# Self attention in a fused decoder kernel: one pair of PSUM banks for the scores, four shared result banks, both halves' exponentials together

## The diff under test

The scores get one tile of two banks in place of two tiles, so the scores of a step wait for all exponentials of the step just before. The two banks that come free go to the shared results, which now take four banks by turns: an operation waits for the read-out of the result four operations earlier. In the list, both halves of the exponentials follow the second carried operation, and the read-out of the third comes behind them. The opening of the next cross attention, which borrows the score banks, gets other banks and waits for them.

```diff
+        self.q_kept = h.count("q_kept")
@@ head_scalar
-            nc.scalar.activation(self.cT[:, :], banks[1][:, 0:GB * S], ACT.Copy).then_inc(self.c_kept.sem, 1)
+            nc.scalar.activation(self.cT[:, :], banks[1][:, 0:GB * S], ACT.Copy)
...
-            nc.scalar.activation(self.bias[:, 2:3], banks[1][:, GB * S + MLP:GB * S + MLP + 1], ACT.Copy)
+            nc.scalar.activation(self.bias[:, 2:3], banks[1][:, GB * S + MLP:GB * S + MLP + 1], ACT.Copy).then_inc(self.c_kept.sem, 1)
@@ self_attention_stage
-        ps_s = [t.ps(f"scores{r}", [P, 2, 512]) for r in range(2)]
+        ps_s = t.ps("scores", [P, 2, 512])
         ps_t = [t.ps(f"turned{e}", [P, 512]) for e in range(2)]
-        bank = [t.ps(f"bank{r}", [P, 512]) for r in range(2)]
+        NBANKS = 4
+        bank = [t.ps(f"bank{r}", [P, 512]) for r in range(NBANKS)]
...
-            behind = (("top", 0), ("exp", 0), ("exp", 1))
+            behind = ((("top", 0),), (("exp", 0), ("exp", 1)))
             for n in range(max(len(ops), len(behind))):
                 if n < len(ops) and 0 <= ops[n][1] < NG:
                     ORDER += [ops[n], read(ops[n])]
                 if later and n < len(behind):
-                    ORDER += [(behind[n][0], x + 2, behind[n][1], 0)]
+                    ORDER += [(kind, x + 2, half, 0) for kind, half in behind[n]]
...
-            r = TURN[source] % 2
-            engine.wait_ge(filled[r].sem, TURN[source] // 2 + 1)
+            r = TURN[source] % NBANKS
+            engine.wait_ge(filled[r].sem, TURN[source] // NBANKS + 1)
...
-        HEAD = (ps_s[1][:, 1, :], ps_s[0][:, 0, :], ps_s[0][:, 1, :], ps_s[1][:, 0, :])
+        HEAD = tuple(ps_s[:, e, :] for e in (0, 1, 1, 0))
...
                         if kind == "head_ctx":
-                            pe.wait_ge(p_ready.sem, 2 * (LAST - 1))
+                            pe.wait_ge(p_ready.sem, 2 * LAST)
                         elif kind == "head_queries":
-                            pe.wait_ge(p_ready.sem, 2 * LAST)
                             pe.wait_ge(xT_ready.sem, 1)
+                        elif kind == "head_values":
+                            pe.wait_ge(next_early.q_kept.sem, 1)
...
                     elif kind == "scores":
-                        if n >= 2:
-                            pe.wait_ge(p_ready.sem, 2 * (n - 1))
+                        if n:
+                            pe.wait_ge(p_ready.sem, 2 * n)
...
```

More of the change, by code:

```diff
@@ L839, in head_scalar @@
             act.wait_ge(self.q_made.sem, 1)
-            nc.scalar.activation(self.q[:, :], banks[3][:, :], ACT.Identity, bias=self.bias[:, 0:1])
+            nc.scalar.activation(self.q[:, :], banks[3][:, :], ACT.Identity, bias=self.bias[:, 0:1]).then_inc(self.q_kept.sem, 1)
     def head_vector(self, dve, nc, kind, banks):
@@ L2010, in self_attention_stage @@
         pn_ready = t.count("pn_ready")
-        filled = [t.count(f"filled{r}") for r in range(2)]
-        freed = [t.count(f"freed{r}") for r in range(2)]
+        filled = [t.count(f"filled{r}") for r in range(NBANKS)]
+        freed = [t.count(f"freed{r}") for r in range(NBANKS)]
         sq_ready = t.count("sq_ready")
@@ L2097, in shared @@
             source = (op[0][:-4],) + op[1:]
-            r = TURN[source] % 2
-            engine.wait_ge(filled[r].sem, TURN[source] // 2 + 1)
+            r = TURN[source] % NBANKS
+            engine.wait_ge(filled[r].sem, TURN[source] // NBANKS + 1)
             return bank[r], freed[r].sem
         def taken(engine, *ops):
-            for r in range(2):
-                counts = [TURN[op] // 2 + 1 for op in ops if TURN[op] % 2 == r]
+            for r in range(NBANKS):
+                counts = [TURN[op] // NBANKS + 1 for op in ops if TURN[op] % NBANKS == r]
                 if counts:
@@ L2126, in _ @@
                     if op in TURN:
-                        r, before = TURN[op] % 2, TURN[op] // 2
+                        r, before = TURN[op] % NBANKS, TURN[op] // NBANKS
                         to = bank[r]
@@ L2155, in _ @@
                                 rows = slice(e * HD, (e + 1) * HD)
-                                last = mm(ps_s[n % 2][:, e, jj * T:(jj + 1) * T], qT[g % 2][rows, c, b * T:(b + 1) * T],
+                                last = mm(ps_s[:, e, jj * T:(jj + 1) * T], qT[g % 2][rows, c, b * T:(b + 1) * T],
                                           kT[g % 2][rows, c, b * T:(b + 1) * T], start=True, stop=True)
@@ L2221, in _ @@
                         for jj in range(HALF):
-                            last = f(probs[n % 2][:, a, jj, :], ps_s[n % 2][:, a, jj * T:(jj + 1) * T], ACT.Exp,
+                            last = f(probs[n % 2][:, a, jj, :], ps_s[:, a, jj * T:(jj + 1) * T], ACT.Exp,
                                      bias=neg[n % 2][:, a, jj:jj + 1], accum_out=z[n % 2][:, a, jj:jj + 1])
@@ L2272, in _ @@
                             dve.wait_ge(p_ready.sem, 2 * (n - 1))
-                        v.tensor_reduce(neg[n % 2][:, :, :], ps_s[n % 2][:, :, :].rearrange("p e (j t) -> p e j t", t=T), AX.X, ALU.max, negate=True).then_inc(neg_ready.sem, 1)
+                        v.tensor_reduce(neg[n % 2][:, :, :], ps_s[:, :, :].rearrange("p e (j t) -> p e j t", t=T), AX.X, ALU.max, negate=True).then_inc(neg_ready.sem, 1)
                     elif kind == "norm":
@@ L2280, in _ @@
                         if n >= 2 and a == 0:
-                            r, at = TURN["attend", n - 2, 0, 0] % 2, TURN["attend", n - 2, 0, 0] // 2
+                            r, at = TURN["attend", n - 2, 0, 0] % NBANKS, TURN["attend", n - 2, 0, 0] // NBANKS
                             dve.wait_ge(filled[r].sem, at + 1)
```

## The computation

```python
def _L1_attn_ref(x, adaptive_scale, Wq, bq, Wk, bk, Wv, bv, Wo, bo, gamma, beta):
    H, HD, D = (16, 64, 128)
    SCALE = HD ** (-0.5)
    B, N, _ = x.shape
    Q = (x @ Wq.T + bq).reshape(B, N, H, HD)
    K = (x @ Wk.T + bk).reshape(B, N, H, HD)
    V = (x @ Wv.T + bv).reshape(B, N, H, HD)
    scores = jnp.einsum('bnhd,bmhd->bhnm', Q, K)
    scores = scores * (SCALE * adaptive_scale)[None, :, None, None]
    w = jax.nn.softmax(scores, axis=-1)
    attn = jnp.einsum('bhnm,bmhd->bnhd', w, V).reshape(B, N, H * HD)
    y = x + (attn @ Wo.T + bo)
    mu = jnp.mean(y, axis=-1, keepdims=True)
    var = jnp.var(y, axis=-1, keepdims=True)
    return (y - mu) / jnp.sqrt(var + EPS) * gamma + beta

x = _layernorm(x + _L1_attn_ref(x, ...))
```

## Where the time went without the edit

| | |
|---|---|
| median of 3 runs | 1846.4 us (1839.13 to 1853.87) |
| the profiled execution | 1854.84 us, span 1853.1 us |
| busy share of the span | TensorE 89%, VectorE 68%, ScalarE 65%, GpSimd 26% |
| scores of the self attention | first at 1114.2 us, last at 1577.0 us |
| exponentials | 512 of 383 ns mean, L2222 |
| maxima of a step | 64 of 1168 to 1225 ns, L2273 |

### One profiled run, no edit

The page is one execution under the profiler, slowest core; times in us unless marked ns, Lnnn a source line. Parts: engine busy times, 40 slices in busy tenths (PEclk is TensorE's granted clock), DMA queues, the critical chain, the costliest instruction groups (busy, mean ns, idle before and its releaser), DMA issues. The chain is left out here.

```text
span 1853.1 us, 28867 instructions
## 1 busy us (share of the span) xinstructions
PE 1646.3 (89%) x10524; PEld 949.1 (51%) x10524; DVE 1260.1 (68%) x1701; ACT 1202.8 (65%) x2569; POOL 481.8 (26%) x402
## 2 busy tenths in 40 slices
PE   5999999999999964888879798999999999789985
PEld 2343444444444422666656535666666566466654
DVE  2778777777777767888815555666666666588854
ACT  3787887787787743788772365555655556377754
POOL 2111011111111134777620002222222222155530
PEclk9999999999999975899995689999999999799977
DMA  3000001000000021000000000000000000000001
GB/s 131 1 12 1 0 7 24 0 0 0 1 0 1 0 48 30 5 6 9 2 2 1 0 1 1 1 1 1 1 1 1 1 1 1 8 8 8 2 1 46
DMA packets 30529, 16.99 MB, mean 9 GB/s; under 512 B 8545, under 2 KB 29246, under 8 KB 30398
## 3 DMA queue, kind: packets, MB, share of 16 engines
q1 hardware_dynamic: 27710, 10.52, 2.3%
q10 hardware_dynamic: 2688, 4.72, 0.7%
HBM read 13.14 MB, written 2.10 MB: 8 GB/s over the span
## 5 line engine op out<-in xcount | busy, mean ns | idle before, releaser
L2247 POOL TENSOR_TENSOR self_probs<-self_probs,self_rz 128x1024 f32<-128x1024 f32 x64 | 121.3, 1895 | 488.9 <-DVE self_rz L2278 488.9
L558 POOL TENSOR_SCALAR gru_decay<-gru_zgate 128x512 f32<-128x512 f32 x96 | 75.2, 783 | 563.1 <-ACT gru_zgate L509 537.1
L2222 ACT ACTIVATE self_probs<-self_scores,self_neg 128x128 f32<-128x128 f32 x512 | 181.4, 383 | 16.8 <-DVE self_neg L2273 16.8
L417 PE MATMUL gru_gate<-gru_xn,gru_whg 128*128 128x512 f32 x384 | 182.2, 597 | 3.5 <-DVE gru_xn L605 3.5
L421 PE MATMUL gru_hid<-gru_xn,gru_whg 128*128 128x512 f32 x384 | 180.4, 592 | 0.0
L429 PE MATMUL gru_out<-gru_y,gru_wo 128*128 128x512 f32 x384 | 178.1, 599 | 0.7 <-DVE gru_y L635 0.6
L1385 ACT ACTIVATE x_pt<-x_turned 77x512 f32<-77x512 f32 x256 | 137.6, 585 | 60.3 <-PE x_turned L1282 59.0
L1282 PE MATMUL x_turned<-const_ident,x_probs 128*77 128x128 f32 x1024 | 147.5, 290 | 20.8 <-POOL x_probs L1434 11.5
L1282 PEld LDWEIGHTS x_turned<-const_ident,x_probs 128*77 128x77 f32 x1024 | 119.6, 154 | 73.2 <-POOL x_probs L1434 25.9
L630 DVE SCALAR_TENSOR_TENSOR gru_ghid<-gru_hid,gru_half_c,gru_sighid 128x512 f32<-128x512 f32 x96 | 71.7, 747 | 107.9 <-ACT gru_sighid L510 107.8
L1491 DVE TENSOR_REDUCE x_m<-x_scores 128x16 f32<-128x1232 f32 x64 | 91.7, 1432 | 49.9 <-PE x_scores L1271 48.6
(11 more groups left out here) (440 smaller groups left out, 3507.7 us busy)
## 6 DMA issues: line engine op xcount, KB each, us to landing
gru_whg<-in_L_attn_Whg ACTq DMA_DIRECT2D x4, 768.0 KB, 9.5
x0e_ctx_in<-in_ctx SPq DMA_DIRECT2D x16, 154.0 KB
gru_xin<-in_x SPq DMA_DIRECT2D x8, 256.0 KB, 2.9
out<-moe_y SPq DMA_DIRECT2D x8, 256.0 KB, 2.2
gru_wo<-in_L_attn_Wo ACTq DMA_DIRECT2D x4, 384.0 KB, 10.6
selfe_raw<-in_L_attn_Wq SPq DMA_DIRECT2D x1, 512.0 KB, 4.5
selfe_raw<-in_L_attn_Wk SPq DMA_DIRECT2D x1, 512.0 KB, 5.7
selfe_raw<-in_L_attn_Wv SPq DMA_DIRECT2D x1, 512.0 KB, 6.8
```

The lines of the kernel that those rows point to most:

```text
L417: mm(ps_gate[n % 2][:, :], whg[:, l, k, DI + c * P:DI + (c + 1) * P], xn[u][:, k, :], start=(k == 0), stop=(k == KH - 1))
L2222: last = f(probs[n % 2][:, a, jj, :], ps_s[n % 2][:, a, jj * T:(jj + 1) * T], ACT.Exp, bias=neg[n % 2][:, a, jj:jj + 1], accum_out=z[n % 2 ...
L2247: pool.tensor_tensor(probs[n % 2][:, :, :, :], probs[n % 2][:, :, :, :], whole, ALU.mult).then_inc(pn_ready.sem, 1)
```

## Forecast, written ahead of the run

The prediction took TensorE to bound the changed stage, with only part of its 11.4 us idle time recoverable. It took 7 us of removed stalls from 1846.4 us, the new wait mostly unseen, for 1839 us, range 1826 to 1853 us.

## Measured

New time over old: 0.9892, so faster.

| | before | after |
|---|---|---|
| median | 1846.4 us (11 runs) | 1826.39 us (11 runs, 1822.6 to 1836.28) |
| ratio | | 0.9892, 95% interval 0.9871 to 0.9913 |
| the profiled execution | 1854.84 us | 1836.28 us, span 1834.6 us |
| first scores to the start of the next stage | 491.9 us | 475.2 us |
| one group of eight steps | 60.28 us | 57.01 us |

The account below looks back on a forecast made before the run.

Parts of the forecast that it names:

- four banks take a wait away: In the changed stage, the attend no longer needs the values' read-out with four banks; 7 us estimated in all.
- TensorE sets the stage's pace: In eight steps from 1290 to 1349 us, TensorE is busy 58.02 of 59 us, ScalarE 33.75, VectorE 37.02.
- faster by over 1%: Outcome for the whole kernel's time, given a chance of 0.1, against 0.83 for within 1%.
- the prediction's own bound: Over 478 us of the stage, only part of TensorE's idle time, 11.4 us, can come back.
- only seen on weight loads, while the matmul before still runs: Bank waits other than for the values' read-out in the stage, set apart from those leaving TensorE idle; no gain counted.
- the stalls behind the values' read-out with TensorE idle: Eleven stalls over 353 us, 2.6 + 2.2 us; 6.3 us over the scores, perhaps 2 us hidden, 7 us estimated.
- This wait should mostly stay unseen: Scores' new wait for the previous step's exponentials: about 1.3 us of slack, less 0.43 us, should mostly hide it.
- The borrowed banks of the next stage's opening: At the next stage's opening, the borrowed banks cost under 1 us, once.

## Afterwards

### Why the direction was right and the size was not

The cause of the gain: an operation on the shared banks no longer waits for the read-out of the result two operations earlier. With four banks kept and only this wait put back, a group of eight steps took 60.29 us and the kernel 1855.33 us; with the wait gone, in the same order of operations, a group took 57.17 us and the kernel 1831.32 us. The kernel before had 60.28 us, the changed one 57.01 us.

- That four banks take a wait away, that TensorE sets the stage's pace and that the kernel gets faster: right.
- The range held by luck. 1839 us was forecast, with a range from 1826 us, and 1826.39 us came; "faster by over 1%", which came, had been given a chance of 0.1. By the prediction's own bound, 11.4 us, no time under 1835 us was possible.
- The failed step is the bound. The prediction took TensorE's idle time, 11.4 us over 478 us, for all that could come back, and said of the other bank waits that they are "only seen on weight loads, while the matmul before still runs". In the five steady groups, those in the middle of the stage with like periods, TensorE was idle for 4.9 us before, and they became 16.4 us shorter. With four banks, the exponentials in the old order, and the waits put back except those behind a values' read-out, the trace of five groups lists no wait of TensorE on another engine, and a group still takes 1.97 us more than with all waits gone: 60% of the 3.27 us. In the rows of before, a wait for a bank holds up the first weight load of the next operation, which then starts with its own matmul and not 0.42 us ahead of it, beside the matmul before. Such a 512-column operation is recorded at 1.12 in place of 1.02 us, and it starts 0.94 to 0.99 us after the one before it in place of 0.85 or 0.86. The trace books that delay as busy. The Trainium skill says as much of the measure: "Perfetto Trace Analysis", section Identifying the Most-Contended Engine, holds matmul busy time to be no good measure of the distance to the roofline and advises, beside another measure, the busy share of the weight loads. This trace agrees: from 1290 to 1349 us matmuls were busy for 58.02 us before and 59.00 us after, as if 1 us had been to gain, and weight loads for 37.58 and 39.76 us.
- The term that was counted, the stalls behind the values' read-out with TensorE idle, was put at 7 us for the stage. Putting the waits behind values' read-outs back on top of the others lengthened a group from 59.14 to 60.29 us, 1.15 us, and the whole stage from 490.3 to 499.5 us, 9.2 us, late weight loads behind such read-outs included: about right.
- "This wait should mostly stay unseen", of the scores' wait for the exponentials of the step before: right in the steady groups, where the single tile of scores with two shared banks and the old order kept 60.29 us. Not in the opening and behind the last steady group: there it cost 8.1 us, and the kernel took 1858.08 us. The prediction had reckoned slack from one steady step and carried it over the stage. In the changed kernel the same stalls stand at 3.23 us in the opening and at 1.32 and 0.30 us in the last group. The opening still became shorter, 95.21 in place of 97.67 us; the part behind the steady groups became longer, 94.94 in place of 92.80 us.
- The two halves of the exponentials standing together play no part in the stage's time: 475.3 us without, 475.2 us with it. A group gets 0.16 us shorter, and the end gives that back: one attend there waits 1.90 us for a values' read-out that now stands behind eight exponentials, and behind it the granted clock is 0.53 from 1567 to 1570 us, for the most part the level of 1.2 GHz. With the old order that attend waits 1.26 us, for another engine, and the clock stays at 1.00.
- The borrowed banks of the next stage's opening, put at under 1 us: nothing was seen of them. From the last scores to the next stage it was 29.99 us before and 30.01 us with the new banks and the old order. In the changed kernel it was 32.35 us, with the attend's wait just told in it.

In all, per group: 1.97 us from late weight loads, 1.15 us from the waits behind values' read-outs and 0.16 us from the order make 3.28 us, against 3.27 us measured. These are the steps of one chain of runs from 60.29 to 57.01 us, so they add up by themselves; taken away in another order the shares could differ.

### What to carry to other kernels

Where an engine is said to be 98% busy, compare the starts of like operations in like places, where nothing waits and where the weight load waits; here 0.85 against 0.94 to 0.99 us, a gain that no idle time showed. A wait on the operand load of the limiting engine was a cost here even while the engine worked, so give its results enough banks that the load can go ahead of the matmul before. And reckon the slack of a buffer given up in the stage's first and last steps too: with two shared banks and one tile of scores the steady steps lost nothing and the ends 8.1 us.

### What the runs showed of the hardware that was not expected

In the changed kernel TensorE stands idle for 3.23 us in the opening, and the matmuls behind run at the lower clock. Timeline of TensorE:

```profile
1131.38 2.08 PE L2161 MATMUL self_scores<-selfh_kT,selfh_qT 64*128 64x128 f32 x16 [3.23 <-ACT self_probs L2227]
1133.38 2.07 PE L2145 MATMUL self_bank<-xT,selfh_w_q 128*128 128x512 f32 x2
1135.25 1.92 PE L2148 MATMUL self_bank<-selfh_w_v,xT 128*128 128x512 f32 x2
1136.96 1.10 PE L2145 MATMUL self_bank<-xT,selfh_w_k 128*128 128x512 f32 x2
```

Busy time by stretch, where the number behind the five engines is the granted clock:

```profile
1131.00:1134.00 3.00, 2.62 (x17) 2.28 (x18) 0.70 (x2) 0.33 (x2) 1.90 (x1) 0.50 0.01 3
1134.00:1136.00 2.00, 2.00 (x3) 0.67 (x2) 0.73 (x1) 0.50 (x1) 0.00 (x0) 0.50 0.00 0
```

The granted clock is 0.50, the level of 1.2 GHz, and 16 score matmuls take 2.08 us in place of 1.16. Before, this place had no such stall and the clock stayed at 1.00. So the single stall cost more than its own 3.23 us: the three operations are 0.92, 0.95 and 0.90 us longer than at the full clock (1.16, 1.12 and 1.02 us).
